# Attention block over 16 images: two attention steps per turn, one whole projection in each

### What is the reference?

```python
qkv = group_norm(xf, gamma, beta) @ w_qkv + b_qkv      # xf: (16, 1024, 512), 32 groups
q, k, v = split(qkv)                                   # heads of 64; q and k scaled by 64 ** -0.25
attn = softmax(einsum('bhqd,bhkd->bhqk', q, k))
out = einsum('bhqk,bhkd->bhqd', attn, v) -> (16, 1024, 512)
return xf + out @ w_out + b_out
```

### What does the change do?

A turn is now two steps. TensorE does one unit of maxima, both scores (two PSUM buffers instead of one), the second unit of maxima, one whole item, then the transposes, statistics and denominators of that turn, then both V products of the same two steps. The items have one PSUM bank instead of two; the transposes, statistics and denominators use the banks of the maxima; the V products have one bank instead of two. VectorE, ScalarE and GpSimd follow in turns; what takes an item out of PSUM (ScalarE, VectorE) comes one turn later, between the two steps' work. The probabilities have 4 buffers instead of 3. In the prologue the x tiles are loaded first, the weights go over ScalarE's queue, and the folding of the V bias into the output bias becomes an item in turn 2. Cut to its core:

```diff
-MAX_LEAD = 11
+TURNS = STEPS // 2
+MAX_LEAD = 12
-NP = 3
+NP = 4
-NXT = 2
+NXT = 3
+ITEMS = ("qk", "v", "out", "bias")
+SIDE = ("x", "group_mean", "group_var")
...
+    for b in range(BATCH):
+        at = IMAGE_TURNS * b
+        for tt in range(TT):
+            put(at - 28 + tt, "x", b, tt)
+            put(at - 14 + tt + 4 * (tt // 4) if b else tt - 7, "v", b, tt)
+            w = at + IMAGE_TURNS + 2 + tt + 4 * (tt // 4)
...
+            put(w, "out", b, tt)
...
+        put(at - 17, "group_var", b)
+        put(at - 17, "scale", b)
     for pair in range(PAIRS):
         for n, (which, i) in enumerate(QK_ITEMS):
-            big(16 * pair - 20 + 2 * n, "qk", pair, which, i)
+            put(8 * pair - 10 + n, "qk", pair, which, i)
...
-        scores = ps("scores", [P, 2, HALF])
+        scores = ps("scores", [P, 2, 2, HALF])
         tops = ps("tops", [P, 2, HALF])
-        pv = ps("pv", [P, 2, HALF])
-        spare = ps("spare", [P, 2, HALF])
+        pv = ps("pv", [P, HALF])
+        item = ps("item", [P, HALF])
...
         @block.tensor
...
+            def do_item(key):
+                kind = key[0]
+                if ITEM_NO[key]:
+                    pe.wait_ge(s_item_taken, ITEM_NO[key])
...
+            for u in range(FIRST_TURN, LAST_TURN + 1):
+                jobs = JOBS.get(u, [])
+                maxima = units(u)
+                for n in maxima[:1]:
+                    unit_tops(n, u)
+                for s in steps(u):
+                    step_scores(s)
+                for n in maxima[1:]:
+                    unit_tops(n, u)
+                for job in jobs:
+                    if job[0] in ITEMS:
+                        do_item(job)
...
+                for s in steps(u):
+                    step_pv(s)
...
         @block.vector
...
+                for n in maxima[:1]:
+                    unit_top(n)
+                for job in JOBS.get(u - 1, []):
+                    if job[0] in ITEMS:
+                        do(job)
+                for s in steps(u)[:1]:
+                    step_sub(s)
+                for n in maxima[1:]:
+                    unit_top(n)
+                for s in steps(u)[1:]:
+                    step_sub(s)
+                for job in jobs:
+                    if job[0] not in ITEMS:
+                        do(job)
...
         @block.gpsimd
...
+            for u in range(FIRST_TURN, LAST_TURN + 1):
+                for s in steps(u):
+                    step_sum(s)
+                for job in JOBS.get(u, []):
                     do(job)
```

More of the change, by code:

```diff
@@ L32, with put @@
 STEPS = BATCH * PER_IMAGE
-MAX_LEAD = 11
+TURNS = STEPS // 2
+IMAGE_TURNS = PER_IMAGE // 2
+BLOCK_TURNS = TT // 2
+MAX_LEAD = 12
 NSLOT = 3
-NP = 3
+NP = 4
 NO = 10
 NRES = 4
-NXT = 2
+NXT = 3
 QK_ITEMS = [(1, 0), (1, 1), (0, 0), (0, 1)]
-PARTS = 2
-BIG = ("qk", "v", "out")
-BANKED = BIG + ("x", "group_mean", "group_var", "denominator")
+ITEMS = ("qk", "v", "out", "bias")
+SIDE = ("x", "group_mean", "group_var")
 def schedule():
     jobs = {}
[L49 to L54, removed]
+    def put(u, *job):
+        jobs.setdefault(u, []).append(job)
+    for b in range(BATCH):
+        at = IMAGE_TURNS * b
+        for tt in range(TT):
+            put(at - 30 + tt, "x_load", b, tt)
+            put(at - 28 + tt, "x", b, tt)
+            put(at - 14 + tt + 4 * (tt // 4) if b else tt - 7, "v", b, tt)
+            w = at + IMAGE_TURNS + 2 + tt + 4 * (tt // 4)
+            if b == BATCH - 1:
+                w = at + IMAGE_TURNS + tt
+            put(w - 1, "residual", b, tt)
+            put(w, "out", b, tt)
+            put(w + 1, "store", b, tt)
+        for ct in range(CT):
+            put(at - 24 + ct // 2, "statistics", b, ct, 0)
+            put(at - 20 + ct // 2, "statistics", b, ct, 1)
+            put(at - 16 + ct // 2, "normalize", b, ct)
+        put(at - 18, "group_mean", b)
+        put(at - 17, "group_var", b)
+        put(at - 17, "scale", b)
@@ L76, in schedule @@
-    for j in range(BLOCKS):
[L77 to L82, removed]
+            put(8 * pair - 10 + n, "qk", pair, which, i)
+    put(2, "bias")
+    for j in range(BLOCKS):
+        put(4 * j - 3, "shift_row", j)
+        put(4 * j + 5, "denominator", j)
+        put(4 * j + 5, "denominator_out", j)
+        put(4 * j + 6, "reciprocal", j)
+        put(4 * j + 6, "reciprocal_out", j)
+        put(4 * j + 7, "divide", j)
@@ L83, in schedule @@
     return jobs
 JOBS = schedule()
[L87 to L109, removed]
@@ L112, with numbered, items_through @@
[L112 to L121, removed]
+FIRST_TURN = min(JOBS)
+LAST_TURN = max(JOBS)
+def numbered(kinds):
+    order = [job for u in range(FIRST_TURN, LAST_TURN + 1) for job in JOBS.get(u, []) if job[0] in kinds]
+    return {job: n for n, job in enumerate(order)}
+ITEM_NO = numbered(ITEMS)
+SIDE_NO = numbered(SIDE)
+def items_through(keys):
+    return max(ITEM_NO[key] for key in keys) + 1
@@ L242, in rows, with units, steps, sides_before @@
             return slice(D * e, D * e + D)
-        def bank_of(key):
-            return spare[:, BANK[key], :]
         def out_no(b, tt):
             return TT * b + tt
+        def units(u):
+            return [n for n in (2 * u + MAX_LEAD, 2 * u + 1 + MAX_LEAD) if 0 <= n < STEPS]
+        def steps(u):
+            return [s for s in (2 * u, 2 * u + 1) if 0 <= s < STEPS]
+        def sides_before(u):
+            return len([job for job in SIDE_NO if SIDE_TURN[job] < u])
+        def dens_before(u):
+            return len([j for j in range(BLOCKS) if DEN_TURN[j] < u])
+        SIDE_TURN = {job: u for u, jobs in JOBS.items() for job in jobs if job[0] in SIDE}
+        DEN_TURN = {job[1]: u for u, jobs in JOBS.items() for job in jobs if job[0] == "denominator"}
+        SIDES_BEFORE = {u: sides_before(u) for u in range(FIRST_TURN, LAST_TURN + 1)}
+        DENS_BEFORE = {u: dens_before(u) for u in range(FIRST_TURN, LAST_TURN + 1)}
         block = ctx.enter_context(nc.Block())
@@ L318, in _ @@
             with nc.allow_non_contiguous_dma("a few small vectors, once"):
[L319 to L328, removed]
-                        do(job)
+                for u in range(FIRST_TURN, LAST_TURN + 1):
+                    for job in JOBS.get(u, []):
+                        do(job)
+                    if u == FIRST_TURN + NXT - 1:
+                        sp.dma_start(gamma_c[:, :], gamma.rearrange("(t p) -> p t", p=P)).then_inc(s_small, 16)
+                        sp.dma_start(beta_c[:, :], beta.rearrange("(t p) -> p t", p=P)).then_inc(s_small, 16)
+                        sp.dma_start(bv[:, :], b_qkv[2 * C:3 * C].rearrange("(t p) -> p t", p=P)).then_inc(s_small, 16)
+                        for which in range(2):
+                            sp.dma_start(bqk[:, which, :],
+                                         b_qkv[which * C:(which + 1) * C].rearrange("(t p) -> p t", p=P)
+                                         ).then_inc(s_small, 16)
+                        sp.dma_start(bias_all[:, :], b_out.rearrange("(a c) -> a c", a=1).broadcast_to([P, C])
+                                     ).then_inc(s_small, 16)
@@ L343, in step_scores, with unit_tops @@
                 slot = pair % NSLOT
-                if s >= 1:
-                    pe.wait_ge(s_sub, s)
+                if s >= 2:
+                    pe.wait_ge(s_sub, s - 1)
                 terms = ((k_hi, q_hi), (k_lo, q_hi), (k_hi, q_lo))
+                if s % (2 * TT) == 0:
+                    pe.wait_ge(s_item_taken, items_through([("qk", pair, *key) for key in QK_ITEMS]))
                 for n, (k, q) in enumerate(terms):
                     for e in range(2):
-                        mm = pe.matmul(scores[:, e, :], k[rows(e), slot, tile(kt)], q[rows(e), slot, half(i)],
+                        mm = pe.matmul(scores[:, s % 2, e, :], k[rows(e), slot, tile(kt)], q[rows(e), slot, half(i)],
                                        start=(n == 0), stop=(n == len(terms) - 1))
                 mm.then_inc(s_scores, 1)
-            def unit_tops(n):
-                j, u = divmod(n, 8)
+            def unit_tops(n, u):
+                j, part = divmod(n, 8)
                 pair, i = divmod(j, NHALF)
                 slot = pair % NSLOT
[L357 to L360, removed]
+                t, kh = divmod(part, NHALF)
+                if part == 0:
+                    pe.wait_ge(s_item_taken, items_through([("qk", pair, *key) for key in QK_ITEMS[:3 + i]]))
                 if n >= 1:
                     pe.wait_ge(s_top, n)
+                if n % 2 == 0:
+                    if DENS_BEFORE[u]:
+                        pe.wait_ge(s_den_taken, DENS_BEFORE[u])
+                    if SIDES_BEFORE[u]:
+                        pe.wait_ge(s_side_taken, SIDES_BEFORE[u])
                 for e in range(2):
@@ L370, in step_pv @@
                 b, pair = s // PER_IMAGE, (j // NHALF) % NPAIR
-                if kt == 0 and j >= 2:
-                    pe.wait_ge(s_o, j - 1)
```

(183 more changed lines are left out.)

157 lines of the change are left out of this document (37 added, 120 removed).

### Where does the old version spend its time?

How to read it: one execution, slowest core, us unless ns; L and a number is a source line. 1 busy time by engine, 2 the same in 40 slices (tenths; PEclk the granted TensorE clock), 3 DMA queues, 4 the chain that set the end, 5 groups by cost and what they waited for, 6 DMA issues and landing times.

```text
span 4505.9 us, 47587 instructions
## 1 busy us (share of the span) xinstructions
PE 4391.6 (97%) x17480; PEld 1823.7 (40%) x17480; DVE 2822.7 (63%) x3015; ACT 1618.7 (36%) x1857; POOL 2460.9 (55%) x1178
## 2 busy tenths in 40 slices
PE   6999999999999999999999999999999999999998
PEld 2344444444444444444444444444444444444443
DVE  2766666666666665666666666666666666666664
ACT  1433333333333333333333333333333333333332
POOL 0555555555555555555555555555555555555566
PEclk8999999999999999999999999999999999999999
DMA  2112112021120211112021021211202111021111
GB/s 68 34 29 62 39 34 73 22 64 39 45 59 22 66 41 51 49 32 71 27 60 47 27 70 28 65 39 34 73 22 64 39 44 60 22 65 42 38 48 59
DMA packets 170566, 211.01 MB, mean 47 GB/s; under 512 B 87008, under 2 KB 87008, under 8 KB 170336
## 3 DMA queue, kind: packets, MB, share of 16 engines
q1 hardware_dynamic: 170336, 207.97, 15.8%
HBM read 172.76 MB, written 35.13 MB: 46 GB/s over the span
## 4 chain that ended last, share of the span: by engine, by line
PE 90%; DVE 4%; DMA 3%; issue 2%; ACT 1%; SPq 0%; POOL 0%; DVEq 0%; ACTq 0%; POOLq 0%
PE spare L405 41%; PE pv L378 21%; PE scores L349 19%; PE tops L364 5%; PE spare L428 3%; DMA shift<-shift_dram 2%; DVE mx L531 1%; DMA shift_dram<-mrow 1%; DVE prob L522 1%; PE spare L416 1%; DVE bn L547 1%; POOL key_sum L634 0%; ACT q_hi L487 0%; DVE q_lo L585 0%; ACT k_hi L487 0%
## 5 line engine op out<-in xcount | busy, mean ns | idle before, releaser
L634 POOL TENSOR_TENSOR key_sum<-key_sum,prob 128x1024 f32<-128x1024 f32 x768 | 1828.7, 2381 | 1186.3 <-ACT prob L454 1183.7
L522 DVE TENSOR_TENSOR prob<-scores,shift 128x1024 f32<-128x1024 f32 x1024 | 1250.4, 1221 | 1065.0 <-PE scores L349 991.1
L454 ACT ACTIVATE prob<-prob 128x1024 f32<-128x1024 f32 x1024 | 1082.1, 1057 | 2235.9 <-DVE prob L522 2235.9
L531 DVE TENSOR_REDUCE mx<-tops 128x2 f32<-128x1024 f32 x1024 | 1244.6, 1215 | 11.3 <-PE tops L364 11.3
L378 PE MATMUL pv<-prob,v 128*64 128x512 f32 x4096 | 1111.3, 621 | 2.4 <-ACT prob L454 1.2
L405 PE MATMUL spare<-xn,wqkv 128*128 128x512 f32 x2048 | 1013.7, 618 | 0.0
L631 POOL TENSOR_TENSOR key_sum<-prob 128x1024 f32<-128x1024 f32 x128 | 302.6, 2364 | 731.4 <-ACT prob L454 731.4
L405 PEld LDWEIGHTS spare<-xn,wqkv 128*128 128x128 f32 x2048 | 347.5, 189 | 655.0 <-issue 655.0
L349 PE MATMUL scores<-q_hi,k_hi 64*128 64x512 f32 x2048 | 512.9, 497 | 31.9 <-DVE prob L522 31.0
L405 PE MATMUL spare<-wqkv,xn 128*128 128x512 f32 x1024 | 508.7, 621 | 6.8 <-ACT xn L479 6.8
L405 PE MATMUL spare<-wout,o 128*128 128x512 f32 x1024 | 508.2, 621 | 0.0
(11 more groups left out here) (49 smaller groups left out, 1696.8 us busy)
## 6 DMA issues: line engine op xcount, KB each, us to landing
shift<-shift_dram SPq DMA_DIRECT2D x128, 512.0 KB, 3.9
xt<-in_x SPq DMA_DIRECT2D x128, 256.0 KB, 2.8
rec<-rec_dram SPq DMA_DIRECT2D x256, 128.0 KB, 2.9
res<-in_x SPq DMA_DIRECT2D x128, 256.0 KB, 3.9
out<-res SPq DMA_DIRECT2D x128, 256.0 KB, 2.5
wqkv<-in_w_qkv SPq DMA_DIRECT2D x4, 768.0 KB, 6.6
shift_dram<-mrow SPq DMA_DIRECT2D x128, 4.0 KB, 2.7
den_dram<-den SPq DMA_DIRECT2D x128, 4.0 KB
```

The lines of the kernel that those rows point to most:

```text
L454: act.activation(prob[:, s % NP, :], prob[:, s % NP, :], ACT.Exp, scale=SCALE).then_inc(s_exp, 1)
L522: dve.tensor_tensor(prob[:, s % NP, :], scores[:, :, :].rearrange("p e q -> p (e q)"), shift[:, j % 2, :], ALU.subtract).then_inc(s_sub, 1)
L531: dve.tensor_reduce(mx[:, j % 2, :, t, kh:kh + 1], tops[:, :, :], AX_X, ALU.max).then_inc(s_top, 1)
L634: pool.tensor_tensor(total, total, prob[:, s % NP, :], ALU.add).then_inc(s_sum, 1)
```

### What were the times without the change?

| | |
|---|---|
| median of 3 executions | 4507.63 us |
| profiled execution: its own time, span | 4507.63 us, 4505.9 us |
| busy: PE, DVE, ACT, POOL | 4391.6, 2822.7, 1618.7, 2460.9 us |
| mean granted clock of TensorE | 0.992 |
| one image in the chain of waits, 1780.54 to 2055.67 us | 275.13 us |
| one maximum (L531, DVE), mean | 1215 ns |
| one low half of q or k (L585, DVE), mean | 751 ns |
| one output added to its residual (L599, DVE), mean | 691 ns |
| power of the group variance (L642, POOL), mean | 1017 ns |
| start of the first V projections in the chain | 53.72 us |

### What did the forecast say?

TensorE's order bounded the kernel before (two steps 8.1 us). Per image 16 x 8.0 + 8 x 9.2 + 8 x 7.6 = 262, plus 11: 273 against 275.1; with x loads saving 10, half returned: 4475 us, between 4370 and 4580.

### What happened to the run time?

Run time went up by 3.0%.

The changed kernel takes 4637.77 us (median; 4632.6 to 4639.96) against 4505.21 us before: a ratio of 1.0296, with a 95% interval of 1.0276 to 1.0316. It is about 3% slower. One of the four executions of the kernel before took 6467.27 us, and the ratio leaves it out. The execution that was profiled has a span of 4638.2 us, 132.3 more than before.

A forecast was written before the change was run, and what follows sets the result against it.

The forecast's parts named there:

- The wait for the bias: After an output item VectorE waits for GpSimd, which adds the bias (1.28 us) only after both sums (2.38 each).
- The turns behind outputs: 8 turns per image after output items: 2.5 sum, 1.3 bias, 0.65 add, 4.6 subtractions, maximum and exponential, about 9.2 us.
- The 11 us an image: Per image, some 11 us added to the turns' 262 for denominators, transposes and the wait for the group variance's power.
- A turn of 7.6 us where nothing waits: TensorE's turn: fewer tile-shape changes save some 0.5 of 8.1 us; second half item about 1.7, second V product 0.86.
- The turns behind q and k items: 16 turns per image: the low half (0.75) joins VectorE's chain, the single item bank holds the next item: 8.0 us.
- All 16 images counted alike: Every image taken at 273 us against 275.1 before, about 30 us less in all.
- the prediction's chain through VectorE: Within a turn: two maxima, each with a subtraction (1.22), exponential (1.06), last V product (about 1.0): about 7.4 us.
- The earlier loads of x: In the prologue, earlier x loads save perhaps 10 us; the single item bank gives about half back in the tail.
- The way to the slower side: Each semaphore hop in VectorE's chain costs more than allowed, 0.3 us per turn over 512 turns: about 4630 us; slower 0.16.

### Why was the prediction wrong?

The prediction was 4475 us, about 30 us faster, with 4370 to 4580 us as its range. The kernel took 4637.8 us, 133 us slower than before.

The main cause of the loss: VectorE takes its work in order, and the change puts two of its waits for GpSimd behind both key sums of a turn, one for the output bias in 8 turns of each image, one for the power of the group variance once in each image. With the bias alone put in front of the sums the kernel took 1.0095 of the time before instead of 1.0296. With the scale of the group norm, which uses the power, alone one turn later it took 1.0095 too. With both it took 0.9935. The two waits turn a gain of 0.65% into a loss of 2.96%.

The wait for the bias was in the forecast at its right size, so the forecast failed at other steps. It is 163 us too low. About 98 us of this are in the 14 middle images, each 4.9 us longer than before in place of 2.1 shorter; 52 are in the first and the last image, 17 at the start and 4 in the tail, and rounding in the forecast takes back 8. Of a middle image the forecast's sum was too low by 3.2 us for the eight turns behind V items, by 2.7 for what it lumped together, the wait for the power among it, and by 1.6 for the sixteen behind q and k items. That both waits gone gives 4474.6 us, the number of the forecast, is chance: the forecast held the bias wait.

- *The turns behind outputs, forecast at 9.2 us from the sum, bias, add, subtraction and exponential:* right, 9.0 to 9.2 measured, though the terms as given add up to 9.05. With the bias first, those without other work took 8.1. The wait costs 5.4 us an image. Against before these turns lost only 1.0 (73.4 against 72.4), because before they held the transposes of x and a wait for the DMA of the shifts, some 3 us.
- *The 11 us an image for denominators, transposes and the wait for the group variance:* this step failed. At the measured lengths of the other turns (16 x 8.10, 8 x 8.00 and 73.4 of 280.7 us) the lump is 13.7 us. The wait was seen, but not priced by itself. It costs 5.2 us an image by the run that moved the scale: 4.1 us of VectorE standing still, 3.3 of TensorE, and then an item at the lower clock, 6.35 us in place of 3.70. The prediction had no term for the clock.
- *A turn of 7.6 us where nothing waits, 0.5 saved on changes of tile shape:* this term failed in size, and it is the largest miss in a middle image. Two terms were named, 0.21 for the item and 0.15 for the V products, which make 0.36 of the 0.5; they gave 0.19 and 0.15. But the maxima took 0.24 back, so the turn is 8.0 us and 8.10 became 8.00. The weight load of the maxima, 0.31 us for a stationary operand that takes every fourth query, ran beside the scores before. Now one of the two follows the V products, and the other has to wait for VectorE to free the bank, so both stand in the open. With neighbouring queries the load took 0.18 us, such a turn 7.75, and the kernel 1.9% less. Why it is not loaded earlier behind V products was not tested.
- *The turns behind q and k items, forecast at 8.0 with the item held back by the low half:* near, 8.10. With neighbouring queries they took 7.98: the first load counts there, the second is hidden behind the low half.
- *All 16 images counted alike:* this step failed too. The first image has no outputs to do and the last none of the next image's items. Before, steps without items were short, down to 4.6 us for two, and the two images took 256.8 and 228.8 us. After, a turn with maxima and no item takes about 7.4 us, the very number of the prediction's chain through VectorE, which it applied only where items fill the turn. The two images grew by 23 and 25 us. With the V products one turn later, out of that chain, the last image took 218.5 us in place of 253.7, which shows the chain at work. In the first image the wait for the power has a share as well: with the scale alone one turn later it took 271.0 us in place of 280.0.
- *The earlier loads of x, forecast to save 10 us:* the first projection does start 9.7 us earlier (44.0 in place of 53.7). But with one bank each of the first q and k items is followed by 1.6 us of waiting for its low half, and later TensorE waits 0.7 us for the copy of a V item or 1.3 us for a maximum. Two items between 70 and 90 us ran partly at the lower clock (5.40 us in place of 3.70, granted clock 0.83 and 0.86 in these two stretches of 10 us). The first scores come 6.8 us later than before (120.2 in place of 113.4). The tail lost 8.6 us, where about 5 were forecast.
- *The way to the slower side, 0.3 us per turn for semaphores, 4630 us:* the time is near, the reason is not. The turns behind q and k items were off by 0.1 us, and with the two waits gone the loss is gone.

Of the 133 us, the middle images hold 69 and the two ends 64. Both waits gone bring the middle images to 270.1 us, 5.6 below before, and what is then still lost is at the ends, where the first image is 16 and the last 12.5 us longer than before. Of the 5.6 us some 3 are the wait for the shifts that the kernel before had and this one has not, so the grouping itself is worth less than this gain.

### What carries over to other kernels?

When steps are grouped, go through each in-order engine and ask of every small job what now stands in front of it: a 1 us operation that others wait for costs whatever long work was grouped ahead of it. A saving on changes of tile shape counts only if the weight loads that used to run behind the neighbouring matmuls still have some to run behind. Price the first and last rounds, where parts of the work are missing, by themselves: a chain that is hidden in a full round is their length.

### What did the runs show of the hardware?

- The weight load of 128 columns took 305 ns with every fourth of 512 queries, which are 16 bytes apart, and 184 ns with neighbouring ones. The Trainium skill (SBUF — State Buffer, "Door 1: The DMA port swizzle (why `[64,N]` ≈ `[32,N]`)") says that accesses which each cross to a new 16-byte line pay a penalty. These two means agree.
- The scale's multiplication of 128x4 took 1.22 us at 2228.74, beside GpSimd's product of 128x512 (2228.68 to 2229.94), and 154 ns in the mean where the scale ran one turn later, away from it. The Trainium skill (GPSIMD Engine Reference, "1. Specifications") says that GpSimd shares its SBUF interfaces with VectorE, with contention for operations with two SBUF inputs, as this one is. The two times agree with that, but no run isolates it.
